# Moving the first loads behind the first stores in a planned attention kernel, with a new model of transfers

## What was changed

`LOADS` is reordered: the masks come before chunk 1's tokens (`x1`), and `x1`, the fixed rows of chunk 0 and the feed-forward weights (`ffn`) are ready for the plan only once a split of chunk 0 is done. The model of a transfer in `plan()` is new: an entry per transfer with its KB, an issue time, half a lag before it and half behind it, a time per KB on the shared wires, and a queue per issuing engine; transfers under 10 KB take no time on the wires. A dependency of the first three exps on `ternary` and one of the first maximum rows on the fixed rows are told to the plan. All constants of `LATER` are new. The code that emits instructions is the same, but for the count of transfers in `loaded`; what differs on the chip is the order of instructions on each engine.

```diff
-LOADS = (("x0", 1, 2300, ()), ("w_k", 1, 1100, ()), ("biases", 2, 200, ()), ("w_q", 1, 1100, ()), ("x0_queries", 1, 1100, ()), ("w_v", 1, 1100, ()),
-         ("x1", 2, 3300, ()), ("masks", 3, 1400, ()), ("fixed_rows0", 4, 3300, ()), ("ffn", 1, 1100, ()), ("fixed_rows1", 4, 3300, ("store", "q", 1)),
-         ("others", 5, 4000, ("store", "k", 1, 1)), ("fixed_rows2", 4, 3300, ("k_load", 1, 1)), ("fixed_rows3", 4, 3300, ("k_load", 2, 1)))
+LOADS = (("x0", ((512, None),), ()), ("w_k", ((256, None),), ()), ("biases", ((60, None), (60, None)), ()), ("w_q", ((256, None),), ()),
+         ("x0_queries", ((256, None),), ()), ("w_v", ((256, None),), ()), ("masks", ((60, None), (60, None), (256, None)), ()),
+         ("x1", ((512, None), (256, None)), ("split", "k", 0, 0)), ("fixed_rows0", ((400, None), (200, None), (400, None), (200, None)), ("split", "q", 0)),
+         ("ffn", ((256, None),), ("split", "k", 0, 1)), ("fixed_rows1", ((400, None), (200, None), (400, None), (200, None)), ("store", "q", 1)),
...
 LATER = {
-    "mode": -100, "k": 650, "q": 1050, "v": 400, "split": -1200, "evacuate": -150, "store": 250, "k_load": 600,
-    "q_load": -450, "x_load": 0, "strips": 350, "reduce": -750, "maximum": -11200, "max_split": -7750, "turn": 250,
-    "max_copy": -5700, "max_load": -12100, "scores": 350, "exp": 950, "values": 350, "copy_out": -4050,
-    "turn_out": 300, "divide": -14800, "residual_load": 9450, "residual_bias": 6600, "y_turn": 0, "y_copy": -1850,
-    "y": 400, "h_turn": 650, "h_copy": -5500, "f": 300, "add": -6800, "deviation": 1450, "normalise": -4600,
-    "y_turn_last": -400, "y_copy_last": -2900, "y_last": -500, "add_last": -5900, "normalise_last": -10450,
-    "h_turn_last": -14050, "h_copy_last": 5450, "f_last": -6700,
+    "mode": -100, "k": 700, "q": 0, "v": 550, "split": -6800, "evacuate": 200, "store": -800, "k_load": 1800,
+    "q_load": -200, "x_load": -150, "strips": 350, "reduce": -1450, "maximum": -8300, "max_split": -18500,
+    "turn": 200, "max_copy": -3900, "max_load": -16150, "scores": 350, "exp": 950, "values": 350, "copy_out": -7700,
+    "turn_out": 150, "divide": -19200, "residual_load": 12850, "residual_bias": 3000, "y_turn": -150, "y_copy": -4850,
+    "y": 500, "h_turn": -50, "h_copy": 500, "f": 700, "add": -5650, "deviation": 1400, "normalise": -5400,
+    "y_turn_last": 0, "y_copy_last": -1200, "y_last": -3350, "add_last": -12050, "normalise_last": -13100,
+    "h_turn_last": -12800, "h_copy_last": 9650, "f_last": -8350,
 }
...
-ISSUE_NS, DMA_LAG_NS = 620, 1900
+ISSUE_NS, POOL_ISSUE_NS, DMA_LAG_NS, KB_NS = 480, 1000, 3400, 3.2
...
-            task(("k_load", c, o), "sp", 3500, [("store", "k", c, o)], count=4)
-            task(("q_load", c, o), "sp", 2100, [("store", "q", c)], count=4)
+            task(("k_load", c, o), "sp", 0, [("store", "k", c, o)], dma=4 * ((240, None),))
+            task(("q_load", c, o), "sp", 0, [("store", "q", c)], dma=4 * ((110, None),))
...
-        task(("max_load", u), "sp", 200, [("max_copy", u)], count=2)
+        task(("max_load", u), "sp", 0, [("max_copy", u), ("load", f"fixed_rows{c}")], dma=((3, 0), (3, 1)))
...
-        task(("exp", m), "act", cols * ACT_NS + 68, [("scores", m)] + ([("values", n - PROB_SLOTS)] if n >= PROB_SLOTS else []))
+        task(("exp", m), "act", cols * ACT_NS + 68, [("scores", m)] + ([("values", n - PROB_SLOTS)] if n >= PROB_SLOTS else [("ternary",)] if n < 3 else []))
...
-    wire = 0.0
+    wire, queued = 0.0, dict.fromkeys(engines, 0.0)
...
-        if count:
-            wire = max(wire, at + ISSUE_NS) + ns
-            free[engine] = at + count * ISSUE_NS
-            ends[name] = max(wire, free[engine]) + DMA_LAG_NS
+        if dma:
+            for k, (kb, half) in enumerate(dma):
+                issued = at + (k + 1) * (POOL_ISSUE_NS if engine == "pool" else ISSUE_NS)
+                begin = max(issued + DMA_LAG_NS / 2, queued[engine])
+                if kb < 10:
+                    queued[engine] = begin
+                    continue
+                wire = queued[engine] = max(begin, wire) + kb * KB_NS
+            free[engine] = issued
+            ends[name] = queued[engine] + DMA_LAG_NS / 2
...
-        loaded = {name: 16 * n for name, n, *_ in LOADS}
+        loaded = {name: 16 * len(dma) for name, dma, _ in LOADS}
```

More of the change, by code:

```diff
@@ new lines @@
+LOADS = (("x0", ((512, None),), ()), ("w_k", ((256, None),), ()), ("biases", ((60, None), (60, None)), ()), ("w_q", ((256, None),), ()),
+         ("x0_queries", ((256, None),), ()), ("w_v", ((256, None),), ()), ("masks", ((60, None), (60, None), (256, None)), ()),
+         ("x1", ((512, None), (256, None)), ("split", "k", 0, 0)), ("fixed_rows0", ((400, None), (200, None), (400, None), (200, None)), ("split", "q", 0)),
+         ("ffn", ((256, None),), ("split", "k", 0, 1)), ("fixed_rows1", ((400, None), (200, None), (400, None), (200, None)), ("store", "q", 1)),
+         ("others", ((64, None), (256, None), (128, None), (256, None), (256, None)), ("store", "k", 1, 1)),
+         ("fixed_rows2", ((400, None), (200, None), (400, None), (200, None)), ("k_load", 1, 1)),
+         ("fixed_rows3", ((400, None), (200, None), (400, None), (200, None)), ("k_load", 2, 1)))
@@ L197, in work, with task @@
     tasks, ring_users = {}, {}
-    def task(name, engine, ns, after=(), ring=(), count=0):
-        tasks[name] = (engine, ns, list(after), count)
+    def task(name, engine, ns, after=(), ring=(), dma=()):
+        tasks[name] = (engine, ns, list(after), dma)
         if ring:
             ring_users[name] = list(ring)
-    for name, count, ns, first in LOADS:
-        task(("load", name), "sp", ns, [first] if first else [], count=count)
+    for name, dma, first in LOADS:
+        task(("load", name), "sp", 0, [first] if first else [], dma=dma)
     task(("prepare",), "dve", 500, [("load", "biases")])
@@ L213, in work @@
         if c >= 2:
-            task(("x_load", c), "sp", 3200, [PROJECTIONS[c - 2][-1], ("store", "q", c - 2)], count=2)
+            task(("x_load", c), "sp", 0, [PROJECTIONS[c - 2][-1], ("store", "q", c - 2)], dma=((512, None), (256, None)))
         for y, name in enumerate(order):
@@ L227, in work @@
             task(("split", *name), engine, 1900 if engine == "dve" else 3350, [("evacuate", *name)])
-            task(("store", *name), "sp", 2200 if name[0] == "k" else 2500, [("split", *name)], count=1 if name[0] == "k" else 2)
+            task(("store", *name), "sp", 0, [("split", *name)], dma=((512, None),) if name[0] == "k" else ((256, None), (256, None)))
         for v in range(2):
@@ L269, in work @@
         if c >= 2:
-            task(("residual_load", c), "sp", 1000, [("add", 0, QT * (c - 1) - 1)], count=1)
+            task(("residual_load", c), "sp", 0, [("add", 0, QT * (c - 1) - 1)], dma=((256, None),))
         task(("residual_bias", c), "pool", 1300, [("residual_load", c) if c >= 2 else ("load", "others")])
@@ L290, in work @@
                  + ([("result_store", r - QT) if k else ("add", 1, r - QT)] if late else []))
-        task(("result_store", r), "sp", 500, [("normalise", 1, r)] + ([("result_store", r - 1)] if r else []), count=1)
+        task(("result_store", r), "sp", 0, [("normalise", 1, r)] + ([("result_store", r - 1)] if r else []), dma=((128, None),))
     return tasks, ring_users
@@ L319, in plan @@
             for name in names[:1 if told else KIND_WINDOW]:
-                engine, ns, after, count = tasks[name]
+                engine, ns, after, dma = tasks[name]
                 if name not in ready:
@@ L323, in plan @@
                         continue
-                    ready[name] = max([ends[a] for a in after if tasks[a][0] != engine or engine == "sp"], default=0.0)
+                    ready[name] = max([ends[a] for a in after if tasks[a][0] != engine or tasks[a][3]], default=0.0)
                 at = max(free[engine], ready[name])
@@ L334, in plan @@
         _, at, name = best
-        engine, ns, _, count = tasks[name]
+        engine, ns, _, dma = tasks[name]
         if engine == "pe":
```

## What the kernel has to compute

```python
qkv = x @ W_attn + b_attn                       # x: 4 x 2048 x 256, 16 heads of 16
att = einsum('bqhd,bkhd->bhqk', q, k) / sqrt(16) / temperature
att = att + slopes[:, None, None] * (key_pos - query_pos)      # then -inf above the diagonal
y = softmax(att) @ v @ W_proj + b_proj
x = layernorm(x + y)
scale = max(mean(abs(weight)), 1e-5)
w_ternary = clip(round(weight / scale), -1, 1)
x = layernorm(x + einsum('bsi,oi->bso', x, w_ternary * scale))
```

## Where the time went without the edit

| what | value |
|---|---|
| time, median of 2 runs | 318.96 us (317.23 to 320.68) |
| the profiled execution's own time | 318.96 us |
| its span in the trace, slowest core (all cores) | 317.2 us (311.2 to 317.2) |
| TensorE matmul busy (PE) | 281.5 us, 89% |
| VectorE, ScalarE, GpSimd busy (DVE, ACT, POOL) | 219.1, 187.8, 54.2 us |
| bytes moved in the span | 26.55 MB, 84 GB/s on average |
| bytes moved in the first 60 us | 12.31 MB, 205 GB/s on average |
| chain that ended last, by engine | PE 61%, DVE 14%, issue 8%, DMA 6%, ACT 4%, SPq 4% |

### Its profile

One profiled execution on the slowest core, in us unless ns is written; L12 is line 12 of the kernel. 1 busy time (PEld: TensorE's weight loads), 2 busy tenths in 40 slices (PEclk: granted clock), 3 DMA queues, 4 the chain that ended last, 5 costly groups with the idle time before them and its releaser, 6 DMA issues.

```text
span 317.2 us, 7762 instructions; the slowest of 8 cores (311.2 to 317.2 us)
## 1 busy us (share of the span) xinstructions
PE 281.5 (89%) x2798; PEld 152.4 (48%) x2798; DVE 219.1 (69%) x541; ACT 187.8 (59%) x378; POOL 54.2 (17%) x117
## 2 busy tenths in 40 slices
PE   5969577989889898999999999988999999999972
PEld 5536343546555354555455445454454454553541
DVE  0252536758749897798989898998979989420152
ACT  1453313484477467755676766756767677689720
POOL 0012603052336220022011000000010000110041
PEclk9796958699999999999999999999999999999997
DMA  6897999789857874100010000000000000010010
GB/s 132 193 271 175 170 287 238 187 228 247 176 137 193 182 186 105 31 3 19 0 53 3 3 0 3 3 3 1 2 3 0 3 3 1 3 35 2 0 36 33
DMA packets 31621, 26.55 MB, mean 84 GB/s; under 512 B 3040, under 2 KB 30176, under 8 KB 31584
## 3 DMA queue, kind: packets, MB, share of 16 engines
q1 hardware_dynamic: 31584, 26.06, 34.4%
HBM read 18.62 MB, written 7.34 MB: 82 GB/s over the span
## 4 chain that ended last, share of the span: by engine, by line
PE 61%; DVE 14%; issue 8%; DMA 6%; ACT 4%; SPq 4%; POOL 1%; POOLq 0%; DVEq 0%; ACTq 0%
PE p_out L785 17%; PE p_score L761 16%; PE p_ring L736 10%; DVE strip_max L1018 5%; PE p_ring L794 4%; DVE strip_max L1021 4%; PE p_ring L716 4%; DMA x_queries_t<-in_xq_t 3%; DMA probs<-in_w_ffn_t 3%; DVE unused L1029 3%; PE p_ring L706 3%; PE p_ring L710 2%; PE p_score L765 2%; SPq L601 1%; PE p_ring L834 1%
## 5 line engine op out<-in xcount | busy, mean ns | idle before, releaser
L907 ACT ACTIVATE probs<-p_score 128x512 f32<-128x512 f32 x272 | 144.0, 598 | 39.7 <-PE p_score L761 25.1
L761 PE MATMUL p_score<-q_stack,k_stack 128*128 128x256 bf16 (+3 forms) x640 | 88.2, 261 | 0.3
L1018 DVE TENSOR_REDUCE strip_max<-p_ring 128x2 f32<-128x1024 f32 x67 | 80.2, 1219 | 10.2 <-PE p_ring L736 9.9
L1029 DVE CUSTOM_DVE_ANT_0 unused<-p_ring,late_strip 128x256 bf16<-128x256 f32 (+1 forms) x128 | 64.4, 552 | 23.9 <-PE p_ring L736 23.6
L785 PE MATMUL p_out<-probs,v_ext 128*17 128x256 f32 (+3 forms) x1280 | 77.4, 353 | 0.9 <-ACT probs L907 0.7
L761 PEld LDWEIGHTS p_score<-q_stack,k_stack 128*128 128x128 bf16 x640 | 53.3, 99 | 32.6 <-ACT probs L907 15.6
L736 PE MATMUL p_ring<-k_stack,q_stack 64*128 64x512 bf16 (+1 forms) x320 | 57.2, 367 | 10.0 <-DVE strip_max L1029 3.7
L1021 DVE TENSOR_REDUCE strip_max<-p_ring 128x1 f32<-128x512 f32 x58 | 37.1, 681 | 6.7 <-PE p_ring L736 6.4
L736 PEld LDWEIGHTS p_ring<-k_stack,q_stack 64*128 64x128 bf16 x320 | 16.2, 93 | 51.5 <-issue 15.0
L785 PEld LDWEIGHTS p_out<-probs,v_ext 128*17 128x17 f32 x1280 | 26.8, 97 | 27.8 <-ACT probs L907 9.9
L765 PE MATMUL p_score<-ident,late_keys 128*128 128x64 bf16 x256 | 29.5, 197 | 0.0
(11 more groups left out here) (72 smaller groups left out, 216.2 us busy)
## 6 DMA issues: line engine op xcount, KB each, us to landing
k_stack<-k_parts SPq DMA_DIRECT2D x32, 192.0 KB, 5.5
k_parts<-parts SPq DMA_DIRECT2D x8, 512.0 KB, 7.0
q_stack<-q_parts SPq DMA_DIRECT2D x32, 96.0 KB, 4.6
x_keys_t<-in_x_t SPq DMA_DIRECT2D x4, 512.0 KB, 7.4
k_stack<-in_k_fixed SPq DMA_DIRECT2D x8, 256.0 KB, 4.4
q_parts<-parts SPq DMA_DIRECT2D x8, 256.0 KB, 6.4
x_queries_t<-in_xq_t SPq DMA_DIRECT2D x4, 256.0 KB, 8.3
q_stack<-in_q_fixed SPq DMA_DIRECT2D x8, 128.0 KB, 5.8
```

The costliest lines, as they stand in the source:

```text
L761: mm = pe.matmul(p_score[slot][:, at:at + cols], k_stack[:, e, jj, i * P:(i + 1) * P], q_stack[:, e, c, jj, q0:q0 + cols], start=True, sto ...
L907: act.activation(probs[n % PROB_SLOTS][:, first:first + cols], p_score[m % SCORE_SLOTS][:, 0:cols], ACT.Exp).then_inc(exp_done, 1)
L1018: dve.tensor_reduce(maxima.rearrange("p e n -> p (e n)"), p_ring[:, low:high + 1], AX.X, ALU.max).then_inc(strips_free, 2)
L1029: dve.tensor_tensor_reduce(unused[len(diagonals) % len(unused)][:, 0:width], p_ring[:, SLOT[item], 0:width], late_strip[:, CH - width:], 1 ...
```

## Timing with the edit

The edit cost 2.1% of the run time.

The changed kernel takes 326.38 us (median of 11 runs, 324.07 to 346.83) against 319.32 us before (median of 10 runs, 317.19 to 332.54). The ratio is 1.0213, with a 95% interval of 1.0171 to 1.0256: the change makes the kernel about 2% slower, and on which side of 2% it lies stays open.

A forecast was written before the change was run, and what follows sets the result against it. The prediction took TensorE as the bound, held up before 60 us by the one queue of transfers. Of about 15 us on offer it counted 5 us in sum: 319.0 - 5.0 = 314.0 us, range 306.0 to 322.0.

The forecast's parts named there:

- idle time before 60 us: TensorE between 20 and 60 us: 8.0 us idle plus 7.2 us of lower clock, about 15 us on offer, all on the path.
- TensorE stays nearly always busy from about 60 us on: TensorE after about 60 us: claimed nearly always busy, its later work fixed, with time lost only before that.
- the first store would land about 4 us sooner: First store of chunk 0: with loads moved behind or between the stores, it lands perhaps 4 us sooner than after 9.4 us.
- bring the first strips 1 to 2 us forward: First strips, at 35.15 us before: gain 1 to 2 us at most, as moved loads still stand ahead and transfer engines are busy.
- the gain from the new order of later work: Work after the first loads: a model pricing issue and queue apart frees the first unit's maximum rows some us sooner.
- the 5 us that the prediction subtracted: Whole gain before 60 us, from earlier strips and sooner maximum rows: 5 us in sum out of about 15 on offer.
- The counter-case that the prediction named: Late chunk 1 tokens idle TensorE, strips stay delayed, bandwidth-optimistic model adds waits: costs 4 us, 323 us; chance of slower 0.16.

## Afterwards

### Why the prediction was wrong

The prediction was 314.0 us, in a range of 306.0 to 322.0; the time is 326.38 us, and "slower" had a chance of 0.16.

The main cause of the slowdown is that the new plan twice leaves TensorE without work in the first 75 us. First, the moved loads bring the tokens of chunk 1 (a quarter of the sequence) too late: with these loads moved alone in the kernel before, the mean span of the cores rose by 4.8 us (316.9 against 312.1), and TensorE waited 3.7 to 6.6 us for these tokens, where it had waited 1.5 to 5.0 us for another load before. That is 2 us more as the mean of the cores; where all of the rest of the 4.8 us arises is not shown. Second, the new order of the compute engines uses up the scores of the first two units of work early. From 65 to 75 us TensorE then has little to do but strips (the products that only serve to find row maxima) in a row, each waiting for VectorE, does 5.3 us of work instead of 9.3, and falls to the lower clock. With all transfers in the old order and only the compute engines in the new one, the mean span was 4.7 us above the kernel before; with the first 71 us of TensorE and ScalarE in the old order too, it was 0.3 us above. The whole change cost 8.7 us in the same comparison.

Point by point:

- That TensorE bounds the kernel, and that idle time before 60 us is on the path, held: work missing at 100 us (5 us) came out at the end. That TensorE stays nearly always busy from about 60 us on did not hold: the larger hole opened at 65 us.
- That the first store would land about 4 us sooner held: 4.1 us after its issue instead of 8.5, as the mean of the cores. That this would bring the first strips 1 to 2 us forward was wrong: they came 2.6 us later (36.3 against 33.7 us). The store landed early because nothing had been issued from 6.1 to 14.4 us, and the load that reads it back was still issued behind all the moved loads, at 24.30 instead of 24.72 us on one core.
- The step that failed most is the gain from the new order of later work, the larger part of the 5 us that the prediction subtracted. The maximum rows of the first unit did take 8.6 instead of 11.1 us on their way, but were issued 3.1 us later, and the first scores ran at 53.4 instead of 52.7 us (all as means of the cores). What the changed kernel gained from 20 to 60 us (1.4 us of work) it more than lost from 65 to 75 (4.0 us).
- The counter-case that the prediction named, TensorE without the projections of chunk 1 and waiting in order for loads, is what happened in the first half. It was given 4 us, and the loads moved alone measured 4.8; as the 4 us came from no measured row, that nearness is luck. The second half, a shortage of scores to put between strips, was not seen at all: the prediction counted the new order of the compute engines only for what it does to the maximum rows, and that order cost 4.7 us with the transfers as before.

On the lower clock: on one core of the changed kernel, TensorE waited 2.14 us for a transfer, the short matmuls behind the wait took 0.61 instead of 0.41 us, and eight matmuls of a projection then took 3.78 us at 72.40 us, where the same eight took 1.89 us four microseconds later. The Trainium skill's page "TensorE: Matmul & The Clock Gate", section "HAM oscillation — how this bites in real kernels", describes how a wait for a transfer leaves the next group of matmuls at the lower clock; this trace agrees. A transfer is not needed for it: on another core of the same execution waits of 0.69 us for ScalarE and 1.07 us for VectorE, between short matmuls, were followed by the lower clock too (3.30 us for such a group of eight, then 1.89).

Open: the new model counts 3.2 ns per KB, which is 320 GB/s, where the kernel before moved 205 GB/s over its first 60 us. That this is why the plan chose these orders is argued and was not tried. The shares also depend on each other: putting the later transfers back returned some 3 us of the changed kernel, and nothing once the first loads were back (317.3 us with them as before, 316.7 with them changed).

### What to carry to other kernels

In this kernel, loads that give the bottleneck engine something to do while a round trip through HBM is under way belonged ahead of the round trip, even though its first store then landed late: before moving such a load, count what the engine can do until it is there. When a change re-plans everything, compare the bottleneck's work (busy time times clock) stretch by stretch up to the end, since gains in one stretch can be taken from the next. And put a fill of independent work between tasks that wait for another engine; using it up early shows as a hole later.

### What the runs showed of the hardware

A store of 512 KB landed 3.4 us after its issue when nothing had been issued for 8 us, and 9.4 us after it behind the first loads (3.1 to 5.5 and 7.5 to 9.4 us over the cores). Waits of 0.69 us for ScalarE and 1.07 us for VectorE, with short matmuls between them, were followed by the lower clock of TensorE, as a wait of 2.14 us for a transfer was. Removing one wait need not move the time: 1.56 us of waiting for fixed rows vanished and 1.07 us of it came back as waiting for maximum rows, with the mean span unchanged within its error (320.3 against 320.7 and 321.3 us).
